# One fused kernel: another order from K and V to the projection, other loads and ranking at the first stage's end, expert lists by lower and higher expert

## The edit

There are four parts. The order from K and V to the projection is another one on TensorE, VectorE and ScalarE: the transpose of kv stands after q tile 2 instead of 3, a pair stands behind each of the q tiles 3 to 7, and the q tiles 8 and 9 of the next chunk are made between the last pairs instead of after them. At the first stage's end, expert 5 is loaded in two halves, the first one a chunk earlier, and experts 6 and 7 are each loaded only once a named tile of x has landed. `rank(NC - 2)` stands ahead of the last projection, and `ranks` and `place` of that chunk stand behind the last `norm2`. Last, a token goes into the first list with the lower number of its two experts and into the second with the higher one, with the scores set to match, so that 7 experts at most have tokens in a list and each list has 70 tiles.

```diff
@@ -22,7 +22,7 @@
 EPS, ZEPS = 1e-5, 1e-6
 
 
-J = (N + E * 127) // 128
+J = (N + (E - 1) * 127) // 128
 BLK = N // 128
 ROW = D + 32
 XROWS = E * N
...
@@ -550,9 +551,9 @@
                 gate(v - 2)
             if v % 4 == 3 and 7 <= v < TT - 1:
                 rank((v - 7) // 4)
-            proj(v)
             if v == TT - 1:
                 rank(NC - 2)
+            proj(v)
             if v > 0:
                 tr2(v - 1)
 
@@ -599,30 +600,29 @@
             q0 = b * 32
             q(q0)
             outer(b * NT + NT - 1)
-            for f in range(1, 4):
-                q(q0 + f)
+            q(q0 + 1)
+            q(q0 + 2)
             kv_transpose(b)
-            den(q0)
-            q(q0 + 4)
-            den(q0 + 1)
-            m_pair(b, 0)
-            for f in range(5, 8):
+            for f in range(3, 8):
                 q(q0 + f)
                 den(q0 + f - 3)
-                m_pair(b, f - 4)
-            m_pair(b, 4)
+                m_pair(b, f - 3)
             den(q0 + 5)
+            q(q0 + 8)
             m_pair(b, 5)
             den(q0 + 6)
             m_pair(b, 6)
+            den(q0 + 7)
+            q(q0 + 9)
             m_pair(b, 7)
             for ch in range(NCH - 1):
                 for m in range(TPC):
                     v = b * NT + ch * TPC + m
                     i = (b * 4 + ch + 1) * 8 + 2 * m
-                    q(i)
-                    den(i - 1)
-                    q(i + 1)
+                    if (ch, m) != (0, 0):
+                        q(i)
+                        den(i - 1)
+                        q(i + 1)
                     den(i)
                     p_step(v)
                     if b + 1 < B and (ch, m) == (NCH - 2, TPC - 2):
@@ -678,7 +678,7 @@
         eng.wait_ge(v_off, 1)
         load_regs(0)
         tile_transpose(0)
-        eng.wait_ge(d_we, 16 * E)
+        eng.wait_ge(d_we, 16 * (E + 1))
         for j in range(2 * J):
             off = eng.snap(regs[(j // 8) % 2][j % 8], min_val=0, max_val=(E - 1) * WE,
                            guaranteed_mod_val=0, out_of_modulus=WE)
@@ -838,14 +838,13 @@
 
             l3 = lg.rearrange("p (m e) -> p m e", e=E)
             g3 = ga.rearrange("p (m e) -> p m e", e=E)
-            o4 = oh[c % 2].rearrange("p (m k e) -> p m k e", k=2, e=E)
             tie = tie_c.unsqueeze(1).broadcast_to([128, 4, E])
-            m1, m2, c1 = gm[:, 0:4], gm[:, 4:8], gm[:, 8:12]
+            m1, m2, i1, i2, low, gap = (gm[:, i * 4:(i + 1) * 4] for i in range(6))
 
             def per_e(ap):
                 return ap.unsqueeze(2).broadcast_to([128, 4, E])
 
-            mx = (m1, m2)[k]
+            mx, ix = ((m1, i1), (m2, i2))[k]
             if k == 0:
                 eng.wait_ge(v_lg, c + 1)
                 if c >= 1:
@@ -853,13 +852,22 @@
             chain(eng.tensor_reduce(mx, l3, axis=AX.X, op=ALU.max))
             chain(eng.tensor_tensor(g3, l3, per_e(mx), op=ALU.is_equal))
             chain(eng.tensor_tensor(g3, g3, tie, op=ALU.mult))
-            chain(eng.tensor_reduce(c1, g3, axis=AX.X, op=ALU.max))
-            chain(eng.tensor_tensor(o4[:, :, k, :], g3, per_e(c1), op=ALU.is_equal))
+            chain(eng.tensor_reduce(ix, g3, axis=AX.X, op=ALU.max))
             if k == 0:
-                chain(eng.scalar_tensor_tensor(l3, o4[:, :, 0, :], -1e30, l3,
-                                               op0=ALU.mult, op1=ALU.add))
+                chain(eng.tensor_tensor(g3, tie, per_e(ix), op=ALU.is_equal))
+                chain(eng.scalar_tensor_tensor(l3, g3, -1e30, l3, op0=ALU.mult, op1=ALU.add))
                 return
-            eng.tensor_tensor(ed, m2, m1, op=ALU.subtract).then_inc(v_ed, 1)
+            o4 = oh[c % 2].rearrange("p (m k e) -> p m k e", k=2, e=E)
+            c4 = clh.rearrange("p (m k) -> p m k", k=2)
+            e4 = ed.rearrange("p (m k) -> p m k", k=2)
+            eng.tensor_tensor(c4[:, :, 0], i1, i2, op=ALU.max)
+            eng.tensor_tensor(c4[:, :, 1], i1, i2, op=ALU.min)
+            eng.tensor_tensor(low, i1, i2, op=ALU.is_gt)
+            chain(eng.tensor_tensor(gap, m2, m1, op=ALU.subtract))
+            eng.tensor_tensor(o4, tie_c.unsqueeze(1).unsqueeze(1).broadcast_to([128, 4, 2, E]),
+                              c4.unsqueeze(3).broadcast_to([128, 4, 2, E]), op=ALU.is_equal)
+            chain(eng.tensor_tensor(e4[:, :, 1], gap, low, op=ALU.mult))
+            eng.tensor_tensor(e4[:, :, 0], gap, e4[:, :, 1], op=ALU.subtract).then_inc(v_ed, 1)
             for m in range(4):
                 nxt = pre[c % 2][:, (m + 1) * 16:(m + 2) * 16] if m < 3 else pre[(c + 1) % 2][:, 0:16]
                 inst = eng.tensor_tensor(nxt, pre[c % 2][:, m * 16:(m + 1) * 16],
@@ -880,12 +888,12 @@
             i = c * TPC % NR
             t4 = tails[:, i:i + TPC, :]
             c1 = gm[:, 8:12]
+            e4 = ed.rearrange("p (m k) -> p m k", k=2)
             eng.tensor_scalar(t4[:, :, 0], tok_c, scalar1=float(c * CH), scalar2=None, op0=ALU.add)
             eng.wait_ge(a_ed, c + 1)
-            chain(eng.tensor_scalar(c1, ed, scalar1=1.0, scalar2=None, op0=ALU.add))
+            chain(eng.tensor_tensor(c1, e4[:, :, 0], e4[:, :, 1], op=ALU.add))
             chain(eng.reciprocal(c1, c1))
-            eng.tensor_copy(t4[:, :, 1], c1)
-            eng.tensor_tensor(t4[:, :, 2], c1, ed, op=ALU.mult)
+            eng.tensor_tensor(t4[:, :, 1:3], e4, c1.unsqueeze(2).broadcast_to([128, 4, 2]), op=ALU.mult)
             eng.wait_ge(v_rk, c + 1)
             chain(eng.tensor_tensor(rt, rt, oh[c % 2], op=ALU.mult))
             chain(eng.tensor_reduce(rowf, rt.rearrange("p (x e) -> p x e", e=E), axis=AX.X, op=ALU.add))
@@ -973,24 +981,17 @@
                 v_evac(u, 3)
                 if over and t < TPC:
                     add_bias(v + 1)
-                if u + 3 < TT:
+                if u + 3 < TT and t < NT - 1:
                     stats1(u + 3)
                 if over:
                     p_last(v)
             q0 = b * 32
             kv_evac(b)
-            m_evac(b, 0)
-            q_mul(q0)
-            for f in range(5, 8):
-                m_evac(b, f - 4)
-                q_mul(q0 + f - 4)
-            m_evac(b, 4)
-            q_mul(q0 + 4)
-            m_evac(b, 5)
-            q_mul(q0 + 5)
-            m_evac(b, 6)
-            m_evac(b, 7)
-            q_mul(q0 + 6)
+            for f in range(8):
+                m_evac(b, f)
+                q_mul(q0 + f)
+            if b + 1 < B:
+                stats1((b + 1) * NT + 2)
             for ch in range(NCH - 1):
                 for m in range(TPC):
                     i = (b * 4 + ch + 1) * 8 + 2 * m
@@ -998,7 +999,8 @@
                     if (ch, m) != (0, 0):
                         resid(v - 1)
                     add_bias(v)
-                    q_mul(i - 1)
+                    if (ch, m) != (0, 0):
+                        q_mul(i - 1)
                     if b + 1 < B and (ch, m) == (NCH - 2, TPC - 1):
                         evac1((b + 1) * NT)
                     if (ch, m) != (0, 0):
@@ -1011,7 +1013,10 @@
             if v + 1 < TT:
                 add_bias(v + 1)
             norm2(v)
-            p_last(v)
+            if v < TT - 2:
+                p_last(v)
+        ranks(NC - 2)
+        place(NC - 2)
         logits(NC - 1)
         choose(NC - 1, 0)
         choose(NC - 1, 1)
@@ -1164,6 +1169,10 @@
                 eng.dma_start(we[e].rearrange("p (i n) -> p i n", i=4),
                               scr_we[e].rearrange("i p n -> p i n")).then_inc(d_we, 16)
 
+        def load_half(e, h):
+            eng.dma_start(we[e].rearrange("p (i n) -> p i n", i=4)[:, 2 * h:2 * h + 2],
+                          scr_we[e][2 * h:2 * h + 2].rearrange("i p n -> p i n")).then_inc(d_we, 16)
+
         def score(c):
             eng.wait_ge(v_ed, c + 1)
             eng.activation(ed, ed, AF.Exp).then_inc(a_ed, 1)
@@ -1219,7 +1228,10 @@
                 q_tile(q0 + f)
                 recip(q0 + f - 3)
             recip(q0 + 5)
+            q_tile(q0 + 8)
             recip(q0 + 6)
+            recip(q0 + 7)
+            q_tile(q0 + 9)
             if b == B - 1:
 
                 eng.wait_ge(p_45, pos_m(b, NPAIR - 1, 1) + 1)
@@ -1228,11 +1240,11 @@
                 for m in range(TPC):
                     v = b * NT + ch * TPC + m
                     i = (b * 4 + ch + 1) * 8 + 2 * m
-                    q_tile(i)
-                    recip(i - 1)
                     if (ch, m) != (0, 0):
+                        q_tile(i)
+                        recip(i - 1)
                         rstd2(v - 1)
-                    q_tile(i + 1)
+                        q_tile(i + 1)
                     if v % 4 == 3 and v >= 7:
                         score((v - 7) // 4)
                     recip(i)
@@ -1241,17 +1253,23 @@
                 if b == B - 1 and ch == 0:
 
                     load_experts((4,))
+                if b == B - 1 and ch == 1:
+
+                    load_half(5, 0)
```

(18 more changed lines are left out.)

## The computation

```python
# x = x + attn(layernorm(x)), then x = x + ffn(layernorm(x))
qkv = (x @ W_qkv.T).reshape(B, N, 3, h, d).transpose(2, 0, 3, 1, 4)
q = exp(-0.5 * square(q)); k = exp(-0.5 * square(k))
kv = einsum('bhnd,bhne->bhde', k, v)
z = 1.0 / (einsum('bhnd,bhd->bhn', q, k.sum(axis=2)) + 1e-06)
out = einsum('bhnd,bhde,bhn->bhne', q, kv, z)          # then @ W_proj.T + b_proj

logits = einsum('bsd,ed->bse', x, gate_w) + gate_b
topv, topi = top_k(logits, 2)                          # two experts of 8 for each token
gate_score = softmax(where(keep > 0, logits, -inf))
expert_out = einsum('bsd,edo->bseo', x, expert_w) + expert_b
out = einsum('bseo,bse->bso', expert_out, gate_score)
```

## Where the time went without the edit

| | us |
|---|---|
| Median of 3 executions | 1757.22 |
| Lowest, highest | 1751.51, 1766.26 |
| The profiled execution, its own time | 1750.96 |
| Its span on the slowest core (1) | 1749.3 |
| Spans of the 8 cores | 1728.0 to 1749.3 |
| Mean granted clock of TensorE on core 1 | 0.974 |
| TensorE (PE) busy | 1638.0, 94% |
| VectorE (DVE) busy | 1104.4, 63% |
| ScalarE (ACT) busy | 734.9, 42% |
| GpSimd (POOL) busy | 540.5, 31% |

### One profiled run, no edit

One profiled execution on the slowest core, in us unless ns is written; L12 is line 12 of the kernel. 1 busy time (PEld: TensorE's weight loads), 2 busy tenths in 40 slices (PEclk: granted clock), 3 DMA queues, 4 the chain that ended last, 5 costly groups with the idle time before them and its releaser, 6 DMA issues.

```text
span 1749.3 us, 35396 instructions; the slowest of 8 cores (1728.0 to 1749.3 us)
## 1 busy us (share of the span) xinstructions
PE 1638.0 (94%) x10340; PEld 799.3 (46%) x10340; DVE 1104.4 (63%) x2155; ACT 734.9 (42%) x1263; POOL 540.5 (31%) x452
## 2 busy tenths in 40 slices
PE   6999999999999999999999998479989999999997
PEld 3444445444444444444544444145545445444443
DVE  6556788656787755788754788535545555555554
ACT  3235774335774335675334775212222222222221
POOL 0000021100221100121100122366656666666664
PEclk9999999999999999999999999689999999999999
DMA  9993345663455663365322666779999998999998
GB/s 291 210 152 62 121 171 183 145 135 73 157 199 177 146 138 85 110 218 185 134 85 74 219 232 219 255 161 194 191 173 189 183 193 167 188 194 185 193 194 130
DMA packets 99103, 293.56 MB, mean 168 GB/s; under 512 B 12757, under 2 KB 29413, under 8 KB 98928
## 3 DMA queue, kind: packets, MB, share of 16 engines
q0 software_dynamic: 62096, 164.70, 48.4%
q1 hardware_dynamic: 32032, 109.19, 19.2%
q10 hardware_dynamic: 4800, 17.42, 3.2%
HBM read 173.44 MB, written 159.40 MB: 190 GB/s over the span
## 4 chain that ended last, share of the span: by engine, by line
PE 76%; DMA 13%; issue 4%; POOL 3%; DVE 2%; ACT 1%; another core or an unknown queue 1%; SPq 0%; DVEq 0%; POOLq 0%; ACTq 0%
PE pk L445 26%; PE pk L693 16%; PE pk L469 13%; PE pk L511 12%; DMA rows<-xs,gidx 9%; PE pk L674 2%; POOL out L379 2%; PE pk L434 2%; PE pk L522 2%; PE pk L481 2%; PE pk L457 1%; DMA xs<-rows,ridx 1%; DMA x<-x 1%; DMA stage<-wkvT 1%; POOL rows L371 1%
## 5 line engine op out<-in xcount | busy, mean ns | idle before, releaser
L693 PE MATMUL pk<-wall,xT 128*128 x2272 | 517.6, 381 | 5.5 <-ACT xT L1272 5.4
L445 PE MATMUL pk<-wkv,lnx 128*128 128x512 bf16 x2048 | 467.0, 381 | 5.0 <-DVE lnx L747 2.5
L315 POOL DMA_INDIRECT xs<-rows,ridx x128 | 132.7, 1037 | 722.3 <-DVE x L806 437.0
L1093 DVE SCALAR_TENSOR_TENSOR z<-pk,rows,z 128x512 f32<-128x512 f32 x284 | 212.9, 750 | 211.2 <-PE pk L693 193.0
L1272 ACT COPY xT<-pk 128x1024 bf16<-128x1024 bf16 x142 | 143.7, 1012 | 454.0 <-PE pk L674 347.1
L693 PEld LDWEIGHTS pk<-wall,xT 128*128 128x128 bf16 x2272 | 216.3, 98 | 243.5 <-issue 45.3
L445 PEld LDWEIGHTS pk<-wkv,lnx 128*128 128x128 bf16 x2048 | 192.7, 98 | 220.2 <-issue 8.5
L1128 ACT ACTIVATE sq<-pk 128x512 f32<-128x512 f32 x256 | 152.5, 596 | 321.6 <-PE pk L445 234.4
L379 POOL DMA_INDIRECT out<-z,oidx x142 | 230.6, 1624 | 175.5 <-DVE z L1093 116.6
L469 PE MATMUL pk<-lnx,wq 128*128 128x512 bf16 x1024 | 250.3, 390 | 0.0
L511 PE MATMUL pk<-mt,q 128*128 128x512 bf16 x1024 | 235.9, 384 | 3.3 <-DVE x L813 3.2
(11 more groups left out here) (114 smaller groups left out, 1363.3 us busy)
## 6 DMA issues: line engine op xcount, KB each, us to landing
x<-x SPq DMA_DIRECT2D x128, 512.0 KB, 5.4
out<-x SPq DMA_DIRECT2D x64, 512.0 KB, 3.0
scr_we<-ew POOLq DMA_DIRECT2D x32, 512.0 KB, 7.4
wall<-scr_we ACTq DMA_DIRECT2D x8, 2048.0 KB
stage<-wkvT SPq DMA_DIRECT2D x8, 1024.0 KB, 14.9
rows<-xs,gidx POOLq DMA_INDIRECT x142
out<-z,oidx POOLq DMA_INDIRECT x142
wq<-wqT POOLq DMA_DIRECT2D x1, 2048.0 KB, 24.7
```

Of the source, the lines that this page charges most:

```text
L315: eng.indirect_dma_start(xs[k], bass.IndirectOffsetOnAxis(ap=ridx[c % 2][:, 2 * m + k:2 * m + k + 1], axis=0), row[v % NR], None).then_inc ...
L445: inst = eng.matmul(bank, lnx[ch][:, dt * CH + m * 128:dt * CH + (m + 1) * 128], wkv[:, dt * 2 * D + fc * 512:dt * 2 * D + (fc + 1) * 512] ...
L693: inst = eng.matmul(pk[(j % 3) * 2 + oc], xT[j % 2][:, dt * 128:(dt + 1) * 128], wall[:, bass.ds(off + (oc * DT + dt) * 1024, 1024)].bitca ...
L1093: inst = eng.scalar_tensor_tensor(s, pk[(j % 3) * 2 + oc], score(j), s, op0=ALU.mult, op1=ALU.add)
```

## Measured

Faster: a run takes 1.2% less time than it did.

| | before | after |
|---|---|---|
| Median, us | 1757.22 (3 executions); 1761.74 with a fourth | 1735.83 (4 executions) |
| Lowest, us | 1751.51 | 1732.39 |
| The profiled execution, its own time | 1750.96 | 1734.77 |
| Its span, slowest core | 1749.3 (core 1) | 1733.2 (core 5) |
| Mean granted clock of that core | 0.974 | 0.976 |

The ratio is 0.9882, with a 95% interval of 0.9843 to 0.9921: the kernel is 1.2% faster, 20.7 us of 1757 by the ratio. The median of 1735.83 us lies within the range of 1706 to 1739 us, 16 us above the forecast of 1720.

The account below looks back on a forecast made before the run. TensorE was taken to bound the kernel where the change acts, but for two gaps in the first stage. Terms of 20 + 9 + 8 = 37 us off 1757 gave 1720 us, range 1706 to 1739.

Parts of the forecast that it names:

- the two terms of the first stage: First stage: 20 us for TensorE's gap behind K and V of four batches, 9 us for the gap at the stage's end.
- The gap after K and V: First stage, behind K and V of each batch: TensorE loses 8 us, 1.4 more to the clock; 5 us a batch gained.
- The load of x: First stage's end: a load takes 15.54 us behind three expert weights, median 5.4; splitting and holding back experts gains 7 us.
- The ranking: First stage's end: the ranking of the chunk before the last stands ahead of the last residual; moving it gains 2 us.
- The second stage: Tiles go from 142 to 140 at 4.1 us a tile, so 8 us gained.
- The other side: Second stage: held-back experts land after first gathered rows, slower scatters cost 0.3 us a tile, 42 us: 1765 us.

## Afterwards

### Why the prediction was right in direction and too large in size

The main cause of the 20.7 us is the new order from K and V to the projection. With it alone the kernel had a ratio of 0.9896 to before, where the whole change had 0.9882. As a mean of four cores, cores 0 to 3, it took 14.1 us off the 1734.7 us of before; the lists alone took 5.1 off and the part at the stage's end (the loads of experts 5 to 7 and the place of the ranking) 2.9, 22.1 in sum. The whole change took 15.6 us off the same mean in the executions of the result, not necessarily on the same chip, and 18.5 off the mean of cores 4 to 7 on the chip where it was repeated. The forecast had 20, 8 and 9 us for the parts, 37 in sum.

The step that failed is the same in the two terms of the first stage. The chain of waits is the work that ended last, followed back from step to step to what released it. The prediction took the length of a piece of that chain for time that an engine lost. The engine had other work for most of it.

**The gap after K and V: forecast 5 us a batch, measured 3.5 to 3.8.** The prediction said that TensorE loses 8 us a batch to reciprocals and copies and 1.4 to a lower clock. It had TensorE run only a few pairs and denominators, 3 us, while the chain was on the other engines for 11.4 us. This failed: two q tiles ran there too, and TensorE was busy for 8.1 us and idle for 3.3. The new order closes about a third of the idle time. From the last product of K and V of batch 3 to the first projection the same matmuls took 25.5 us instead of 29.1 with the whole change, and only 1.3 of these 3.6 us are idle time. The other 2.3 are busy time of the same matmuls, which is the clock: it was granted at the 1.2 GHz level behind K and V 30 times of 32 before (8 cores, 4 batches), and 3 times of 32 after. So the waits for copies were real and the new order shortens them, but most of the gain in that batch came by the clock, the smaller of the two causes in the forecast. In 10 us behind K and V of batches 1 and 2 the mean granted clock was 0.73 and 0.71 before and 1.00 after. That agrees with the Trainium skill, TensorE: Matmul & The Clock Gate, "What's actually happening": "the default state is throttled, and activity releases the throttle". The last q tile of the first stage came 15.0 us earlier with the whole change, 3.75 a batch, and 13.9 us with the new order alone, 3.5 a batch.

**The load of x: forecast 7 us, measured 1.2 to 1.5.** The prediction said that a load of x takes 15.54 us behind the experts' weights where the median is 5.4, and counted the difference as lost time. Here the same step failed. The 15.54 us are how long the transfer ran. VectorE was busy with residuals, statistics and ranking until 1094.1 us and waited only 1.46 us for that load, and 2.27 us for the next one, which the prediction did not count. In the mean of the 8 cores it waited 2.6 us for x. With the loads split and held back and the ranking moved these waits were gone on all 8 cores, and the time from the last q tile to the last projection went from 35.7 to 34.2 us. With the order and the lists already changed, the same part took it from 36.2 to 35.0. What remains is the run of residual, statistics, bias and ranking on VectorE with projections at a lower clock between them, and no load is waited for in it.

**The ranking: forecast 2 us, measured 4.3, and then lost again.** With `rank` ahead of the last projection and `place` behind the last normalization, the second half of the last residual starts 0.7 us after the start of the last projection's last matmul instead of 5.0. The loads were changed in the same run, so this split is by place in the trace. The same kernels have a new delay of 3 to 4 us in the mean of the cores a little later: on the four cores of one die, on VectorE, ScalarE and TensorE there, operations that wait for a semaphore start 1 to 5 us late while the tile table is worked out. It was in all three profiles of kernels with the part at the stage's end, and in none of before, the order alone, the lists alone, or both. So the delay comes with the end part; by what, was not found. In the profile of the result small operations of 0.17 to 0.32 us on VectorE lie 1.3 to 1.6 us apart, where before has no gap above 0.2 us between operations of VectorE. The Trainium skill, Perfetto Trace Analysis, under "Per-instruction lifecycle: what the profiler-reported window actually captures", says that a semaphore's update becomes visible to the engines only behind the end that the profiler reports. The gaps lie behind such an end; whether they are that update is not shown. One thing that differs between the kernels is that GpSimd's 8 sends of one chunk and the 4 of the next follow each other almost without a pause with the end part (0.3 us on 22 of the 24 cores), and with a pause of at least 4.8 us without it. But they do so on both dies, so this alone is not the cause, and it was not tried by itself.

**The second stage: forecast 8 us, measured 5.** Two tiles are worth 7.2 us in the mean of cores 0 to 3: the lists with 140 tiles are that much faster than the same lists with 142. Lists by lower and higher expert cost 2.1 us by themselves, a term that the prediction did not have, which leaves 5.1. Single profiles of the stage are a weaker witness, since two of one kernel are 8 us apart: the profile of the result shows nothing of this gain, 582.5 us for 140 tiles against 580.2 for 142. A second profile of the same kernel on another chip has 574.6, as have the lists alone (574.1) and the order with the lists (574.4): what looked like a slower tile came with the execution or the chip and not with the kernel.

**The other side.** The strongest way to a slower kernel had the held-back experts land after the first gathered rows and the tiles 0.3 us slower. Neither was seen: the tiles of the repeated profile are within 0.03 us of before, and TensorE's longest wait at the start of the second stage is for the gathered rows (6.5 us on the slowest core of the result) and not for weights. The forecast's 1765 us for this case are 45 above 1720; the slower tiles give 42, and no price was stated for the wait for the experts.

**The range.** It is in part luck that the time lies within 1706 to 1739 us. The reason given for the range was that the gap after K and V may close wholly or by half. With 9.4 us a batch and the other terms as they were, that gives 1702 to 1721 us. The measured median is outside of it.

What stays open: the cause of the delay on one die, where the 2.1 us of the lists lie, and whether the whole change is faster than the order with the lists. The means of cores 4 to 7 are 1714.7 us (standard error 1.7) and 1715.4 (0.7), no difference that can be measured. Open too is whether the parts add up, 22.1 us in sum against 15.6 and 18.5.

### What to carry to other kernels

Before a piece of the chain of waits is counted as a loss, look up how long the engine that it holds up was idle in the same window. Here a transfer took 15.5 us and the wait for it 1.5, and a chain through two other engines took 11.4 us while TensorE was idle for 3.3. Look up the granted clock of the stretch as well: a sparse stretch can cost more by the clock than by its idle time. Where work of one engine is put between the small steps of two others, put the busy times beside each other before sizing the gain: in the 9.9 us that the chain still spends off TensorE after the change, ScalarE is busy for 9.1. And before a difference of 1% in one stage is explained, take a second profile of the same kernel: 8 us of this stage's time came and went with the execution or the chip.

### What the runs showed of the hardware

- On one die of a chip, operations that wait for a semaphore started 1 to 5 us late for some 12 us, on VectorE, ScalarE and TensorE alike, while the other die's cores ran the same program without it. It was cores 4 to 7 in the profile of the result and of the stage's end alone, and cores 0 to 3 on the chip of the repeated change. On the two chips where before was timed often enough to tell, that is the die whose cores take longer in before too: 1744.0 us against 1734.7, and 1745.4 against 1733.2. Whether the two belong together is not shown.
- Dies of one chip differ steadily: in 20 or more executions of before, cores 0 to 3 took 1734.7 us and cores 4 to 7 took 1744.0, with standard errors of 0.4 and 1.7. The slowest core's time, which is the metric, stands 4 to 26 us above the mean of the 8 cores in the executions of all these kernels that the ratios use, and hides gains of 3 to 5 us that the mean of a die shows.
- TensorE's granted clock fell to the 1.2 GHz level behind K and V in 30 of 32 cases before (8 cores, 4 batches) and in 3 of 32 after, with the same matmuls in another order. In batch 3 the whole change took 2.3 us off the busy time of these matmuls and 1.3 us off the idle time between them.
